# Graph attention on one core: the one-hot compare takes its row of column numbers from PSUM instead of SBUF

### What is the reference?

```python
z = (x @ W).reshape(num_nodes, heads, d)
el = jnp.einsum('nhd,hd->nh', z, a_l)
er = jnp.einsum('nhd,hd->nh', z, a_r)
e = el[src] + er[dst]
e = jnp.where(e > 0, e, NEG_SLOPE * e)
m = jax.ops.segment_max(e, dst, num_segments=num_nodes)
ex = jnp.exp(e - m[dst])
s = jax.ops.segment_sum(ex, dst, num_segments=num_nodes)
alpha = ex / s[dst]
msg = z[src] * alpha[:, :, None]
out = jax.ops.segment_sum(msg, dst, num_segments=num_nodes)
```

### What does the change do?

A row of 128 column numbers is copied into free columns of PSUM bank 4, the bank that also receives the destination terms (32 columns with two heads, 16 with one), once at the start of each pass. The compare reads this copy in place of the row in SBUF. Its second operand (the destination numbers) and its result stay in SBUF, and shapes and types stay as they were.

```diff
@@ -853,6 +853,7 @@
     at_edge = core.bank(4, GS * 2 * heads).rearrange("p (j n) -> p j n", j=GS)
+    iota_ps = core.bank(4)[:, 2 * P:3 * P]
@@ -920,7 +921,7 @@
                 nc.vector.tensor_tensor(
-                    pick[:, q], core.iota_col[:].unsqueeze(1).to_broadcast([P, GS, P]),
+                    pick[:, q], iota_ps.unsqueeze(1).to_broadcast([P, GS, P]),
                     core.step_dst[:, cols(g, GS)].unsqueeze(2).to_broadcast([P, GS, P]), ALU.is_equal)\
                     .then_inc(pick_set, 1)
@@ -1067,7 +1068,8 @@
                 nc.vector.memset(known, 0.0)
-                dve.drain()
+            nc.vector.tensor_copy(iota_ps, core.iota_col[:])
+            dve.drain()
             select(0, 0, 0)
```

### What did one profiled run look like?

One profiled execution on the slowest core, in us unless ns is written; L12 is line 12 of the kernel. 1 busy time (PEld: TensorE's weight loads), 2 busy tenths in 40 slices (PEclk: granted clock), 3 DMA queues, 4 the chain that ended last, 5 costly groups with the idle time before them and its releaser, 6 DMA issues. The chain is left out here.

```text
span 5652.8 us, 87547 instructions
## 1 busy us (share of the span) xinstructions
PE 3733.7 (66%) x18941; PEld 2627.4 (46%) x18941; DVE 3877.1 (69%) x11128; ACT 2112.1 (37%) x6995; POOL 3579.5 (63%) x3698
## 2 busy tenths in 40 slices
PE   1567666667657777677398666666667566656667
PEld 0355555455434444444245544444445344444445
DVE  5589999999767777777686765555554455555556
ACT  0289999999345555555131000000003000000004
POOL 1177777777077777777331377777772777777762
PEclk9789999999878888888698888878888778888779
DMA  1344444444144444444301633333332333333332
GB/s 38 105 124 125 126 127 126 126 126 127 53 127 127 126 127 125 127 126 127 111 0 40 163 106 105 105 105 105 105 105 75 109 105 105 105 105 105 105 91 94
DMA packets 286473, 602.78 MB, mean 107 GB/s; under 512 B 71335, under 2 KB 144357, under 8 KB 286390
## 3 DMA queue, kind: packets, MB, share of 16 engines
q0 software_dynamic: 169600, 466.20, 31.2%
q1 hardware_dynamic: 99654, 120.05, 7.0%
q10 hardware_dynamic: 17136, 15.63, 0.8%
HBM read 555.40 MB, written 46.21 MB: 106 GB/s over the span
## 5 line engine op out<-in xcount | busy, mean ns | idle before, releaser
L900 POOL DMA_INDIRECT work<-rows_gat,idx_ring x1760 | 1749.9, 994 | 840.5 <-issue 443.0
L1787 POOL DMA_INDIRECT work<-rows_gin,gin_idx x1764 | 1670.9, 947 | 788.0 <-issue 670.7
L1905 PE MATMUL psum<-work,hot 128*128 128x257 f32 (+1 forms) x3528 | 1256.3, 517 | 802.9 <-DMA work<-rows_gin,gin_idx 417.8
L1846 DVE SCALAR_TENSOR_TENSOR arena<-arena,step_same,psum 128x257 f32 (+1 forms) x1764 | 849.5, 482 | 951.5 <-PE psum L1905 734.0
L1905 PEld LDWEIGHTS psum<-work,hot 128*128 128x128 f32 x3528 | 872.5, 263 | 1154.6 <-issue 576.1
L1102 PE MATMUL psum<-arena,hot 128*128 128x258 f32 (+1 forms) x3520 | 1097.0, 442 | 261.6 <-DVE arena L962 215.0
L962 DVE SCALAR_TENSOR_TENSOR arena<-arena,psum 128x129 f32 (+1 forms) x2640 | 952.8, 389 | 122.5 <-PE psum L1102 54.2
L1151 ACT ACTIVATE arena<-hot,arena 128x128 f32<-128x128 f32 x2640 | 793.7, 387 | 520.0 <-DVE arena L932 477.7
L1102 PEld LDWEIGHTS psum<-arena,hot 128*128 128x128 f32 x3520 | 671.2, 213 | 553.6 <-DVE arena L962 333.6
L1174 ACT ACTIVATE arena<-work,arena 128x129 f32<-128x129 f32 (+1 forms) x2640 | 891.9, 425 | 11.0
L1087 PE MATMUL psum<-ident,arena 128*128 128x128 f32 x2640 | 445.6, 315 | 392.7 <-DVE arena L976 253.1
(11 more groups left out here) (293 smaller groups left out, 3520.5 us busy)
## 6 DMA issues: line engine op xcount, KB each, us to landing
arena<-dl_rows SPq DMA_DIRECT2D x220, 256.0 KB, 3.7
work<-rows_gin,gin_idx POOLq DMA_INDIRECT x1764, 2.8
work<-rows_gat,idx_ring POOLq DMA_INDIRECT x1760
rows_gat<-work SPq DMA_DIRECT2D x49, 130.0 KB, 1.9
rows_gat<-work SPq DMA_DIRECT2D x49, 129.0 KB, 2.2
rows_gin<-arena ACTq DMA_DIRECT2D x49, 128.5 KB, 3.5
x_rows<-arena ACTq DMA_DIRECT2D x49, 128.0 KB, 2.3
work<-x_rows SPq DMA_DIRECT2D x49, 128.0 KB, 3.7
```

Of the source, the lines that this page charges most:

```text
L900: nc.gpsimd.indirect_dma_start(ring[:, c, j], None, table, bass.IndirectOffsetOnAxis(ap=idx_ring[:, c, j:j + 1], axis=0)).then_inc(rows_in ...
L1787: nc.gpsimd.indirect_dma_start(ring[:, c, j], None, table, bass.IndirectOffsetOnAxis(ap=idx_ring[:, c, j:j + 1], axis=0)).then_inc(rows_in ...
L1846: nc.vector.scalar_tensor_tensor(own, own, same[:, j:j + 1], sums(j), ALU.mult, ALU.add)\
L1905: nc.tensor.matmul(sums(j), pick[:, c % 2, j], ring[:, c, j], start=True, stop=True)\
```

### How long did it take before?

| | |
|---|---|
| time, median of 3 runs | 5652.34 us (5641.16 to 5654.65) |
| the profiled execution's own time | 5654.63 us |
| its span in the profile | 5652.8 us |
| PE busy | 3733.7 us (66%) |
| DVE busy | 3877.1 us (69%) |
| ACT busy | 2112.1 us (37%) |
| POOL busy | 3579.5 us (63%) |

### What happened to the run time?

Faster: a run takes 0.62% less time than it did.

| | before | after |
|---|---|---|
| time, median | 5651.41 us (4 runs, 5641.16 to 5654.65) | 5612.35 us (4 runs, 5608.58 to 5624.98) |
| ratio, 95% interval | 1 | 0.9938 (0.9918 to 0.9958) |
| span of the profiled execution | 5652.8 us | 5609.0 us |

Faster by 39 us, where 68 us were forecast; the median lies just above the range.

The account below looks back on a forecast made before the run. The prediction took GpSimd's gathers to bound the second attention pass, and GpSimd and VectorE together the first. Gains of 48, 18 and 2 us summed to 68 us, giving 5584 us, range 5560 to 5612 us.

Parts of the forecast that it names:

- That the SBUF operand holds the gathers: Attention passes: a compare with row and operand both in SBUF seems to hold GpSimd; from PSUM each gather takes 947 ns.
- Second pass, 48 us: Second attention pass: gathers 0.44 us shorter per group, over 110 groups 48 us, all on the path.
- First pass, 18 us: First attention pass: gathers 0.30 us shorter per group, 33 us in all, 18 counted because VectorE is nearly full.
- The shorter compare, 2 us: Attention compare from PSUM: 1199 ns against 1225, at most 3 us in the first pass, 2 us counted.
- The way to the other side: Reads of bank 4 collide with TensorE's writes, each compare 0.2 us longer, gathers still held: about 5674 us; slower, chance 0.02.

### Why was the prediction right in its mechanism and wrong in its size?

The forecast was 5584 us, 68 us faster: 48 us in the second attention pass, 18 in the first and 2 from a shorter compare. Measured were 5612.35 us, 39 us faster.

The main cause of the gain: a gather (an indirect DMA that GpSimd issues) that starts while VectorE compares two operands that both lie in SBUF is held, and ends 0.82 us after the compare does; and the second attention pass is paced by these gathers. With one operand in PSUM none is held. In the second pass GpSimd's busy time fell by 44 us and the pass by 43 us (1144 to 1101 us). With the operand moved in the second pass alone, the kernel came to 0.9937 of the time before (0.9920 to 0.9954), about what the whole change gave (0.9938, and 0.9922 in a second set of runs).

- **That the SBUF operand holds the gathers: right.** Before, 205 of 209 gathers that started inside a compare took over 1.0 us, after none of 208. Turned the other way it holds too: with the GIN compares moved from PSUM to SBUF, their gathers rose from 947 to 1020 ns and the kernel by 124 us. The Trainium skill states the rule (SBUF — State Buffer, section "Who interferes with whom"): a VectorE instruction with two SBUF inputs contends with a GpSimd instruction that reads SBUF, and one with at most one such input, outside its two-port modes, doesn't. The trace agrees, 205 of 209 against 0 of 208; these gathers read their list of row numbers (`idx_ring`) from SBUF. The same section infers that a `tensor_tensor` spares descriptor generation. Whether a gather is held in reading its list or in making descriptors no run here separates.
- **Second pass, 48 us: right in kind, a little too large; 43 measured in the profile, 26 to 45 by the runs with the operand moved there alone.** Between two gathers there GpSimd is idle for 0.305 us, before as after, so nothing else holds it up and all of the hold is on the path. Eight gathers at 0.949 us with 0.305 us before each make 10.03 us; the groups now take 1100.5/109 = 10.10 us on average. The term came from a stretch in which a gather took 1002 ns; over the whole pass the mean was 999 ns, and it fell to 949, not 947.
- **First pass, 18 us: the step that failed.** The prediction read from 10.49 us per eight gathers that GpSimd and VectorE share the limit there, and counted about half of GpSimd's gain, without a row for the half. With the operand moved in the first pass alone the time fell by 10 us (0.9983, 4 to 16 us by the interval); of 38 us taken from GpSimd in the changed kernel's profile 5 us reached the pass, and in a second profile of it none (1164 us, where the pass took 1163 before the change). The 10.49 us are an average over undisturbed groups and slow ones (over 10.6 us). Eight unheld gathers need 9.98 us (0.947 and 0.30 us each), while an undisturbed group takes 10.2 us for reasons of its own, so GpSimd had 0.2 us of slack. The hold had filled this slack: in an undisturbed group before the change one gather was held for 0.22 us, and in one after it a gather starts 0.20 us later. GpSimd looked back-to-back because the hold was booked as busy time.
- **What paces the first pass instead** is, as far as the runs show, the round of a group through VectorE, TensorE and ScalarE; TensorE's part in it was not tested. VectorE's work counts: with 0.53 us of that work per group taken out (half of each compare) the undisturbed groups fell from 10.20 to 10.07 us, close to the 10.06 us of such groups in the second pass of that execution, so the gathers' pace lies just beneath. With 1.1 us of ScalarE work per group taken out they still took 10.20 us. Neither edit made the kernel faster: with half of each compare gone 61 of 109 groups were slow instead of 43. That the edit did this isn't shown, since a first pass left as before had 59 slow groups in one execution; why they become more or fewer stays open.
- **The shorter compare, 2 us: wrong.** It takes 1224 ns from PSUM and 1225 from SBUF. The estimate scaled 1349 ns for 1152 columns in proportion; the difference to 1024 columns is 125 ns, 0.98 ns a column, so some 220 ns of it don't scale.
- **The way to the other side, a compare 0.2 us longer because its reads of bank 4 collide with TensorE's writes: it didn't come.** The longest of the 220 compares took 1229 ns before and 1227 ns after.
- **The rest:** by the profile the two passes gained 43 + 5 us, and 8 us were lost behind the attention passes, in code that didn't change: from the last compare of the second pass to the end it took 2955 us before and 2963 after, and between 2953 and 2969 us in other executions of the same code. So of the 29 us between forecast and result some 13 are the first pass, 5 the second, 2 the compare and 8 this spread. Without the spread the time would have lain within the stated range (up to 5612 us), so that it lay just outside is in part chance; the first pass, sized wrongly, isn't.

### What carries over to other kernels?

When GpSimd issues gathers, look at which of them are long and lay VectorE's instructions with two SBUF operands beside them; moving one operand to PSUM takes the hold away and needn't lengthen the instruction itself (1224 against 1225 ns here). The gain is the hold only in stages that the gathers pace. Compare the gathers' time without the hold with the length of an undisturbed group before counting it: a held engine looks saturated while it merely fills its slack.

### What was not expected of the hardware?

- VectorE never waited for a gather in this compare (1211 to 1229 ns before, 1206 to 1227 ns after), but a short one-operand instruction did get longer after the change: the read of the gathered terms (line 932 before, 933 after) rose in the first pass from a mean of 233 to 342 ns, 12 us in all. Before, then after:
```profile
L932 DVE TENSOR_SCALAR arena<-work,low 128x16 f32<-128x16 f32 x109 | 25.4, 233 | 39.6 <-DMA work<-rows_gat,idx_ring 38.7
...
L933 DVE TENSOR_SCALAR arena<-work,low 128x16 f32<-128x16 f32 x109 | 37.2, 342 | 34.1 <-DMA work<-rows_gat,idx_ring 34.1
```
After the change 86 of the 110 reads of this pass start 0.45 to 0.65 us after a gather does, and take 371 ns on average; the other 24 take 231 ns. With half of each compare left out only 4 reads start so, and the mean of all is 241 ns. So a running gather seems to lengthen this read, and part of what the first pass gained may have gone there; no run was made to test it.
- After the change 23 gathers still took over 1.0 us, up to 1.22 us, 19 of them in the second pass, where they end 0.82 us after the other compare (line 1003, bf16, one tensor operand), as the held ones did. In the timeline after:
```profile
2496.95 0.48 DVE L1003 TENSOR_SCALAR arena<-arena,part 128x1024 bf16<-128x1024 bf16 x1
2497.03 1.22 POOL L901 DMA_INDIRECT work<-rows_gat,idx_ring  x1 [0.30 <-issue]
```
- The first pass has slow groups, mostly three or four in a row, in the kernel before from 542 us on about every 126 us, and with the change too. In one of them after the change 16 transposes took 3.68 us where the group before took 2.20 us, and the granted clock from 649.5 to 653.3 us was 0.50, which is 1.2 GHz:
```profile
639.39 2.20 PE L1089 MATMUL psum<-ident,arena 128*128 128x128 f32 x16 [2.38 <-DVE arena L977]
...
649.58 3.68 PE L1089 MATMUL psum<-ident,arena 128*128 128x128 f32 x16 [2.39 <-DVE arena L977]
```
In the profiles of all kernels 32 to 61 of 109 groups took over 10.6 us and the pass between 1156 and 1181 us, which is more than the change moved in it.
